# Bias matmuls of two expert products side by side in the two row halves of TensorE

**Profiler page.** The page is one execution under the profiler, slowest core; times in us unless marked ns, Lnnn a source line. Parts: engine busy times, 40 slices in busy tenths (PEclk is TensorE's granted clock), DMA queues, the critical chain, the costliest instruction groups (busy, mean ns, idle before and its releaser), DMA issues.

```text
span 532.0 us, 8536 instructions
## 1 busy us (share of the span) xinstructions
PE 469.9 (88%) x2806; PEld 149.4 (28%) x2806; DVE 439.5 (83%) x962; ACT 348.1 (65%) x704; POOL 245.0 (46%) x388
## 2 busy tenths in 40 slices
PE   6489988989999989997999979998899979998866
PEld 4122222322233213331232212332232212332342
DVE  6899799989898989899798977979789988962247
ACT  3036788787776667676777667776677668777311
POOL 7669511460457237562358226563332225222552
PEclk9577999999999999999999989999999999999978
DMA  7311001200120002100120002100120000000001
GB/s 253 109 41 57 28 2 57 73 0 4 51 77 1 2 23 86 43 0 23 46 82 2 1 22 65 64 1 1 43 83 26 2 21 1 3 4 21 0 2 38
DMA packets 19636, 19.38 MB, mean 36 GB/s; under 512 B 3845, under 2 KB 17285, under 8 KB 19593
## 3 DMA queue, kind: packets, MB, share of 16 engines
q1 hardware_dynamic: 18632, 18.06, 10.3%
q10 hardware_dynamic: 960, 0.79, 0.4%
HBM read 3.23 MB, written 2.10 MB: 10 GB/s over the span
## 4 chain that ended last, share of the span: by engine, by line
PE 58%; DVE 20%; ACT 11%; POOL 5%; issue 5%; DMA 0%; POOLq 0%; ACTq 0%; DVEq 0%
PE pv_bank L870 18%; PE a_bank L846 12%; DVE neg_max L632 11%; PE d_bank L929 6%; ACT probs L566 5%; PE d_bank L857 4%; ACT prod L554 4%; PE a_bank L929 4%; PE a_bank L896 3%; PE d_bank L916 2%; PE d_bank L925 2%; PE d_bank L900 1%; PE d_bank L931 1%; DVE prod L670 1%; POOL sum L440 1%
## 5 line engine op out<-in xcount | busy, mean ns | idle before, releaser
L632 DVE TENSOR_REDUCE neg_max<-d_bank 128x1 f32<-128x512 f32 x512 | 331.0, 682 | 46.8 <-PE d_bank L857 44.6
L566 ACT ACTIVATE probs<-a_bank 128x512 f32<-128x512 f32 x512 | 278.2, 599 | 89.3 <-PE a_bank L846 88.7
L846 PE MATMUL a_bank<-q_rows,k_rows 64*128 64x512 bf16 x512 | 169.5, 389 | 23.7 <-ACT prod L554 11.4
L857 PE MATMUL d_bank<-k_rows,q_rows 64*128 64x512 bf16 x512 | 175.3, 397 | 9.9 <-DMA k_rows<-qk_parts 8.0
L870 PE MATMUL pv_bank<-probs,v_ones 128*32 128x512 f32 x1024 | 138.2, 612 | 0.0
L440 POOL TENSOR_TENSOR sum<-prod 128x512 f32<-128x512 f32 x29 | 36.9, 1273 | 147.3 <-ACT prod L554 126.6
L846 PEld LDWEIGHTS a_bank<-q_rows,k_rows 64*128 64x128 bf16 x512 | 37.5, 93 | 201.0 <-ACT probs L566 125.6
L857 PEld LDWEIGHTS d_bank<-k_rows,q_rows 64*128 64x128 bf16 x512 | 37.7, 94 | 31.3 <-DVE neg_max L632 21.8
L929 PE MATMUL d_bank<-w_exp,xn_t 128*128 128x512 f32 x82 | 45.2, 633 | 0.0
L670 DVE TENSOR_TENSOR prod<-d_bank,combine_w 128x512 f32<-128x512 f32 x35 | 24.1, 689 | 24.2 <-PE d_bank L931 18.0
L554 ACT ACTIVATE prod<-a_bank,combine_w 128x128 f32<-128x128 f32 x92 | 26.2, 370 | 24.7 <-PE a_bank L931 7.6
(11 more groups left out here) (121 smaller groups left out, 460.0 us busy)
## 6 DMA issues: line engine op xcount, KB each, us to landing
q_rows<-qk_parts SPq DMA_DIRECT2D x96, 64.0 KB, 2.1
k_rows<-qk_parts SPq DMA_DIRECT2D x84, 64.0 KB, 2.1
x_all<-x SPq DMA_DIRECT2D x8, 256.0 KB, 6.2
layer_out<-y SPq DMA_DIRECT2D x7, 256.0 KB, 2.0
k_rows<-qk_parts ACTq DMA_DIRECT2D x12, 64.0 KB, 2.1
w_exp<-experts SPq DMA_DIRECT2D x1, 512.0 KB
q_rows<-max_rows SPq DMA_DIRECT2D x32, 16.0 KB
q_rows<-zero_rows SPq DMA_DIRECT2D x6, 64.0 KB
```

Of the source, the lines that this page charges most:

```text
L566: act.activation(probs[:, a % NPROBS, :], a_tile("st", a)[:, :], ACT.Exp).then_inc(a_done, 1)
L632: V.reduce_max(neg_max[:, n % 2, t, c:c + 1], d_tile("s", u)[:, :], AX_X, negate=True)\
L846: T_.matmul(a_tile("st", a)[:, :], k_rows[b % 2][strip, pair, keys], q_rows[b % 2][strip, pair, :], start=True, stop=True).then_inc(a_fill ...
L857: T_.matmul(d_tile("s", u)[:, :], q_rows[b % 2][strip, pair, queries], k_rows[b % 2][strip, pair, :], start=True, stop=True).then_inc(d_fi ...
```

**Starting point.**

| quantity | value |
|---|---|
| median of three executions | 535.21 us (533.76 to 537.75) |
| the profiled execution's own time | 533.79 us |
| its span | 532.0 us |
| mean granted TensorE clock | 0.966 |

**Computes.**

```python
def _L0_ffn_ref(inputs, gate_w, gate_b, expert_w, expert_b):
    x = inputs.reshape(-1, D)
    gate_probs = jax.nn.softmax(x @ gate_w.T + gate_b, axis=-1)
    weights, selected = jax.lax.top_k(gate_probs, TOP_K)
    ...
    combine_w = jnp.einsum('tk,tke->te', norm_w, one_hot)[:, :NUM_TRUE]
    expert_out = jnp.einsum('td,edh->teh', x, expert_w) + expert_b[None, :, :]
    out = jnp.einsum('te,teh->th', combine_w, expert_out)
    ...
x = x + _L0_attn_ref(_layernorm(x, axis=-1), ...)
x = x + _L0_ffn_ref(_layernorm(x, axis=-1), ...)
```

**Modification.** The bias rows of the first four experts are put on partitions 0 to 2 and those of the last four on partitions 64 to 66, with matching ones in ones3. The two bias matmuls of a token tile (64 rows each) are issued together ahead of both of its products, which then accumulate onto them; in the last sequence they stay single. Both halves of a tile now stand in one slot, and e2b goes from the D ring to the A ring.

```diff
-POOL_SETUP = 7
+POOL_SETUP = 8
 TASKS = (
-    (1, "e1a", -2, "D"), (4, "e1b", -2, "A"), (6, "ctx1", -1, "D"), (9, "rows1", 0, "A"), (12, "ctx_t", -1, "A"),
+    (1, "e1a", -2, "D"), (1, "e1b", -2, "A"), (6, "ctx1", -1, "D"), (9, "rows1", 0, "A"), (12, "ctx_t", -1, "A"),
...
-    (26, "xn2_t", -1, "A"), (27, "k", 2, "A"), (30, "logits", -1, "D"), (33, "e2a", -2, "D"), (36, "e2b", -2, "D"),
-    (38, "ctx0", 0, "D"), (41, "rows3", 0, "A"), (44, "e3a", -2, "D"), (47, "e3b", -2, "A"), (53, "rows0", 1, "A"),
-    (57, "e0a", -1, "D"), (60, "e0b", -1, "A"),
+    (26, "xn2_t", -1, "A"), (27, "k", 2, "A"), (30, "logits", -1, "D"), (33, "e2a", -2, "D"), (33, "e2b", -2, "A"),
+    (38, "ctx0", 0, "D"), (41, "rows3", 0, "A"), (45, "e3a", -2, "D"), (45, "e3b", -2, "A"), (53, "rows0", 1, "A"),
+    (57, "e0a", -1, "D"), (57, "e0b", -1, "A"),
 )
...
-        eb_rows = sb("eb_rows", [P, NE * P], BF16)
+        eb_rows = sb("eb_rows", [P, NE // 2 * P], BF16)
...
-                    sync.dma_start(eb_rows[0:3, :], eb_parts[:, :, :]).then_inc(eb_loaded, 16)
+                    for half in range(2):
+                        sync.dma_start(eb_rows[64 * half:64 * half + 3, :], eb_parts[:, :, 512 * half:512 * half + 512])\
+                            .then_inc(eb_loaded, 16)
...
-            pool.wait_ge(pool_setup, 4)
-            pool.memset(ones3[0:3, :], 1.0).then_inc(pool_setup, 1)
+            pool.wait_ge(pool_setup, 5)
+            for half in range(2):
+                pool.memset(ones3[64 * half:64 * half + 3, :], 1.0).then_inc(pool_setup, 1)
+            pool.wait_ge(pool_setup, 7)
...
+            def bank_free(b, name):
+                if (name, b) in a_at:
+                    wait(pe, a_done, a_at[name, b] - NA + 1)
+                    return a_tile(name, b), a_filled
+                wait(pe, d_done, d_at[name, b] - ND + 1)
+                return d_tile(name, b), d_filled
+
+            def expert_biases(b, name):
+                bank, _ = bank_free(b, name)
+                half = e_of(name)[1]
+                rows = slice(64 * half, 64 * half + 64)
+                T_.matmul(bank[:, :], ones3[rows, :], eb_rows[rows, :], start=True, stop=False)
+
             def task(b, name):
...
+                if name[0] == "e":
+                    paired = b < B - 1
+                    if not paired:
+                        expert_biases(b, name)
+                    elif name[2] == "a":
+                        expert_biases(b, name)
+                        expert_biases(b, name[:2] + "b")
+                bank, filled = bank_free(b, name)
...
-                    T_.matmul(bank[:, :], xn2_t[:, b % 2, P * t:P * t + P],
-                              w_exp[:, 512 * half:512 * half + 512], start=True, stop=False)
-                    last = T_.matmul(bank[:, :], ones3[:, :], eb_rows[:, 512 * half:512 * half + 512],
-                                     start=False, stop=True)
+                    last = T_.matmul(bank[:, :], xn2_t[:, b % 2, P * t:P * t + P],
+                                     w_exp[:, 512 * half:512 * half + 512], start=False, stop=True)
```

More of the change, by code:

```diff
@@ L873, in values @@
                 last.then_inc(pv_done, 1)
-            def task(b, name):
[L876 to L881, removed]
+            def bank_free(b, name):
[9 more added lines that the diff above has]
+                T_.matmul(bank[:, :], ones3[rows, :], eb_rows[rows, :], start=True, stop=False)
+            def task(b, name):
+                if name[0] == "e":
[6 more added lines that the diff above has]
+                bank, filled = bank_free(b, name)
                 if name.startswith("rows"):
@@ L939, in _ @@
                     pe.wait_ge(late_loaded, LATE_DMAS * 16)
-                    pe.wait_ge(eb_loaded, 16)
+                    pe.wait_ge(eb_loaded, 32)
                 for s in range(SLOTS):
```

**Estimate beforehand.** The prediction took TensorE to be the bound where the change acts. From 535.2 us it took 6 for paired biases and 3 for weighing waits, added 0.3 for setup: about 526.5 us, range 518.5 to 533.5.

**Outcome.** Change in run time: -2.7%.

The changed kernel takes 520.76 us (median of 4, 519.6 to 521.98) against 534.49 us before (533.43 to 537.75): the ratio of the means is 0.9733, with a 95% interval of 0.9684 to 0.9783. The profiled execution took 519.6 us, its span 517.8 us.

The account below looks back on a forecast made before the run.

Parts of the forecast that it names:

- e2b: Task: tile 2's product with the last four experts, slot 36 to 33; weighing moves from VectorE (0.69 us) to ScalarE (1.5 us).
- e3b: Task: tile 3's product with the last four experts, A ring; the change moves it from slot 47 to 45.
- e1b: Task: tile 1's product with the last four experts, A ring; the change moves it from slot 4 to 1.
- e0b: Task: tile 0's product with the last four experts, A ring; the change moves it from slot 60 to 57.
- One bias slot a pair: On TensorE, 28 pairs' two bias matmuls overlap, costing one 0.31 us slot instead of two: 8.7 us, about 6 gained.
- the 30% that VectorE was thought to hold: Of the 8.7 us saved on TensorE, about 70% counted as on the path, VectorE holding part: 6 us.
- TensorE's wait for ScalarE's weighing: TensorE's 19 waits for A-ring products to be weighed, 11.4 us, fall to about 8 us: 3 us gained.
- The choice of slot: All products now stand two slots ahead of a values matmul, whose 1 us covers most of the weighing.
- GpSimd's longer setup: The longer setup on GpSimd may cost 0.3 us.
- The way to a slower kernel: Pairs hold TensorE over 2 us, weighing lags, 28 products wait 1.0 us each: about 543 us; slower by over 1%: 0.08.

**Why the prediction was right, and where it was wrong.**

The time was 520.76 us, the forecast 526.5 us with a range of 518.5 to 533.5. The direction and the range held, but the account behind the sum was wrong in several places, and that it came within 6 us is in part luck: a large gain and a large loss that it left out partly cancel.

**The main cause is the new places of the A-ring halves, above all that of e3b; the bias matmuls come second.** Moving only e1b, e3b and e0b, with every bias matmul as before, took the kernel from 534.84 to 517.83 us, 17.0 us, more than the change's own 13.7. Moving only e1b and e0b took it to 532.84, so e3b's two slots are worth about 15 us, its own wait for weighing and the clock included. The largest piece is a wait that the prediction's account left out: TensorE waited 9.7 us for GpSimd's split of the maxima (the bfloat16 parts of the next sequence's first maxima), which stood behind the sum of tile 3, which waited for e3b. Taking that wait away by GpSimd's order alone gave 11.6 us (535.37 to 523.78). What failed is the account of the waits: of TensorE's waits it costed only the largest, and left out its neighbour of 9.7 us, which hung on the moved slot.

**One bias slot a pair: 28 times 0.31 us, 8.7 us of TensorE, of which 70%, 6 us, were to arrive.** The mechanism was right; the price and the share were both off, and their errors cancel. The two bias matmuls start together at 285.46 and hold TensorE for 0.31 us. But a bias matmul is worth only 0.22 us of the order: with the same places, pairing shortens a pair from 2.65 to 2.43 us, 6.2 us in all. And all of that arrives where the clock is full, without the 30% that VectorE was thought to hold: a sequence takes 58.97 us with the moves alone and 58.10 with pairing added, four times 0.22. In the whole kernel pairing took the moves alone from 526.13 to 520.76 us, 5.4 us; by the two ratios to the kernel before, 0.9822 and 0.9733, 4.8. In the old places it is the same: leaving out 28 bias matmuls shortened a full-clock sequence from 60.64 to 59.78 us. The kernel gained only 2.1 us by it, with its executions at a lower mean clock (a median of 0.958 against 0.963), which by an estimate is worth 3 us.

The Trainium skill ("TensorEngine Tiling (Array Packing)", Key Properties) says that tiles work independently of each other and that changing the tiling mode drains the engine. The trace agrees with both: the pair starts together, and it takes 0.21 us from a score's start to a half-row bias, where the mode stays, but 0.31 us from there to a full-row product, where it changes.

**TensorE's wait for ScalarE's weighing, 11.4 us down to about 8, 3 us gained.** The choice of slot was read rightly, its size was not: none of the 11.4 us is left. Yet in the whole kernel this wait was worth less than its length. With e1b and e0b alone moved it fell by 6.7 us and the time by 2.5; a full-clock sequence fell by 0.77 us, from 60.64 to 59.87, and more falls of the clock took back much of the rest. With the pairs three slots ahead of a values matmul instead of two, 12.2 us of it came back and the kernel took 3.9 us more than the change. A full-clock sequence took 58.31 us against 58.10, and two other waits are gone there: 7.3 us for VectorE and 4.7 ahead of the max-row transposes. In the two profiles 3.6 of the 3.9 us lie after the first 418 us.

**What the prediction did not charge: packing.** The full set of moves, both halves in one slot and e2b on ScalarE, with the bias matmuls as before, took 526.13 us, 8.3 us more than the three moves alone, although it shortens TensorE's order by another 8.1 us. A new wait of 7.3 us for VectorE, 11 times, stands ahead of the context transposes; moving the pairs three slots later removed it. Part of the 8.3 us is the clock: that run's profile has a low stretch from 466 to 474 us, at 0.50 from 468 to 472. A full-clock sequence took 58.97 us against 58.24, so packing itself costs 0.73 us a sequence. Whether the shared slot or e2b's ring makes the wait was not separated. The account in round numbers: 17 us from places, 8 lost to packing and its clock, 5 back from pairing; for one sequence at full clock 2.4, 0.7 and 0.9 us.

**GpSimd's longer setup, 0.3 us.** The wait of TensorE's first warm-up matmuls grew from 2.9 to 3.4 us.

**The way to a slower kernel**, that a pair holds TensorE so long that every product waits 1.0 us for the weighing, did not come about. A pair holds TensorE 2.4 us, and two slots ahead of a values matmul the weighing wait was zero. Even in the worse place it was 12.2 us in 25 waits, half a microsecond each.

**A wait can cost the clock behind it as well.** In the kernel before, one of the 1.9 us waits for the split was followed by a granted clock of 0.50, that is 1.2 in place of 2.4 GHz, and the matmuls behind it took 3.97 us where they took 2.38 at full clock. With the waits of 1.9 us kept and the weighing waits shortened, four such falls were seen; with the waits for the split gone, none between 131 and 460 us. The mean granted clock of the timed executions shows the same: medians of 0.972 with GpSimd's order alone, 0.963 in the kernel before, 0.958 with the weighing waits alone shortened. Over 530 us, 0.009 of the clock is an estimated 4.8 us, so of the 11.6 us gained by GpSimd's order about 7 are the wait itself. Why the clock falls behind some of these waits and not behind others stays open. The Trainium skill ("TensorE: Matmul & The Clock Gate", What's actually happening) states that the clock is gated down to 1.2 GHz by lack of activity and is let up again by activity; these rows agree, with the fall behind a wait and the return under full load.

**What to carry to other kernels.**

When a change moves tasks, follow each moved task to everything that waits for its result, on the engines that are "not the bottleneck" too: GpSimd was 46% busy, and its fixed order cost 11.6 us, the clock included. Test the move without the operation it was meant to serve: three slot numbers gave more than the whole change, and moving one name in GpSimd's order gave most of it. An idle gap on TensorE is to be priced with the clock behind it, not by its length alone. And before a small gain is called lost to waits, compare one stretch at full clock: there leaving out the bias matmuls gave all that their time promised.

**What the runs showed of the hardware.**

A wait of 1.9 us in the middle of dense work was followed by a granted clock of 0.50 in some sequences and not in others, in the same place of the order: of five such waits once in the profile before, twice with 28 bias matmuls left out, four times with e1b and e0b moved. A full-row bias matmul between two full-row products takes TensorE 0.22 us from start to start, and 0.31 us where half-row work comes next. With it left out there, the next half-row work started 0.21 us earlier: the matmul costs the same in both places, and the change to half-row work about 0.1 us more.
